# A four-part graph network: order of work at the ends of the attention layers, counts two steps ahead, and further unused matmuls

### What is the reference?

```python
def gat_layer(x, src, dst, W, a_src, a_dst, b):
    h = (x @ W).reshape(N, H, C)                        # H = 8, C = 8
    alpha_s = jnp.einsum('nhc,hc->nh', h, a_src)
    alpha_d = jnp.einsum('nhc,hc->nh', h, a_dst)
    e = jax.nn.leaky_relu(alpha_s[src] + alpha_d[dst], NEG_SLOPE)
    m = jax.ops.segment_max(e, dst, num_segments=N)
    ex = jnp.exp(e - m[dst])
    denom = jax.ops.segment_sum(ex, dst, num_segments=N)
    alpha = ex / (denom[dst] + 1e-16)
    out = jax.ops.segment_sum(h[src] * alpha[:, :, None], dst, num_segments=N)
    return out.reshape(N, H * C) + b
...
def _rgcn_conv(x, src, dst, edge_type, W_r, W_root, b):
    seg = dst * r + edge_type
    msg = x[src]
    agg = jax.ops.segment_sum(msg, seg, num_segments=n * r).reshape(n, r, d)
    cnt = jax.ops.segment_sum(jnp.ones((msg.shape[0],), x.dtype), seg, num_segments=n * r).reshape(n, r, 1)
    mean = agg / jnp.maximum(cnt, 1.0)
    out = jnp.einsum('nrd,rdk->nk', mean, W_r)
    return out + x @ W_root + b
...
    # last block
    x = agg + h
    x = jax.nn.relu(_bn(x @ W1 + b1, gamma1, beta1))
    x = jax.nn.relu(_bn(x @ W2 + b2, gamma2, beta2))
...
x = _layernorm(x + GAT3(x)); x = _layernorm(x + RGCN2(x)); x = _layernorm(x + GIN(x)); x = _layernorm(x + WGIN_BN2(x))
```

### Which lines change?

It has six parts. In the last iteration of an attention layer VectorE makes the one-hots of the ends and takes the first looked-up half before its scans, and TensorE turns the logits and the maxima between parts of the addition, with 6 in place of 12 zero matmuls behind. Behind the third attention layer three of four vector operations that split the RGCN weights go from GpSimd to VectorE, and residual and bias are added in one pass. The node features of an RGCN layer are split into bfloat16 parts in two sets (8 and 17 tiles), the first of which releases the products. In the first RGCN round the counts are looked up two halves ahead. Five unused matmuls stand before the last half but one of every round. In the batch norms 8 unused matmuls replace 10, 12 ahead of a wait replace 16 behind it, and 9 stand between the sums and the sums of squares.

```diff
 LOTS = (0, 13), (13, TILES)
+PLANES = (0, 8), (8, TILES)
 EIGHTS = (0, 8), (8, 16), (16, 24), (24, TILES)
...
         self.vec = signal(f"rel{l}_vec")
-        self.inp = signal("exp_in", l)
+        self.inp = signal("exp_in", len(PLANES) * l)
         self.xs, self.tr, self.xT = (signal("exp_" + k, TILES * l) for k in ("xs", "turned", "xT"))
...
-    for n, c in enumerate(w_halves):
-        pool.wait_ge(w_cast, n + 1)
-        pool.tensor_tensor(w_full[:, c], w_full[:, c], w_part[0][:, c], ALU.subtract).then_inc(w_rest, 1)
-    for n, c in enumerate(w_halves):
-        pool.wait_ge(w_cast, n + 3)
-        pool.tensor_tensor(w_part[2][0:D, c], w_full[0:D, c], w_part[1][0:D, c], ALU.subtract).then_inc(w_rest, 1)
+    pool.wait_ge(w_cast, 3)
+    pool.wait_ge(w_rest, 2)
+    c = w_halves[0]
+    pool.tensor_tensor(w_part[2][0:D, c], w_full[0:D, c], w_part[1][0:D, c], ALU.subtract).then_inc(w_rest, 1)
     for _, r in rels:
...
         def parts_out(t, zeroth=False):
+            if isinstance(t, int) and t == 2:
+                ex.inp.wait(act, 2)
             if not zeroth:
...
-        def add(i, a, h):
-            to = places(0, i * 2 + h)
+        def add(i, a, h, steps=range(HALF), to=None):
+            to = to or places(0, i * 2 + h)
             if h == 0:
...
                     turn_ends()
-            for k in range(HALF):
+            for k in steps:
                 s = h * HALF + k
...
                                 start=True, stop=True, skip_group_check=True)
-            if h == 1:
+            if h == 1 and s == RUN - 1:
                 ins.then_inc(r.summed.sem, 1)
+            return to
...
                 look(i * 2, 0)
-                add(i - 1, (b - 1) % 2, 1)
+                r.hot.wait(pe, i + 1)
                 turn_logits(i, b, j)
                 look(i * 2 + 1, 1)
+                to = add(i - 1, (b - 1) % 2, 1, range(3))
                 turn_maxima(i)
-                add_nothing(12)
+                add(i - 1, (b - 1) % 2, 1, range(3, HALF), to)
+                add_nothing(6)
                 return
...
             look(0, 0)
+            look(1, 1)
         with pe.Fori(0, LOADS // PARTS) as i:
...
                 if counting:
-                    look(i * PARTS + (b + 1), (b + 1) % 2)
+                    look(i * PARTS + (b + 2), b % 2)
                 add(i * PARTS + b, b % 2, b, i * (16 * HALF) + 16 * HALF)
         for half in range(LOADS - 1, HV):
-            if counting and half + 1 < HV:
-                look(half + 1, (half + 1) % 2)
+            if counting and half == LOADS - 1:
+                for h in range(half + 2, HV):
+                    look(h, h % 2)
             if half == LOADS - 1:
                 keep_busy(16)
+            if half == HV - 2:
+                keep_busy(5)
             if half == HV - 1:
...
         for half in range(LOADS - 1, HV):
+            if half == HV - 2:
+                keep_busy(5)
             if half == HV - 1:
...
         if l:
+            keep_busy(12)
             pe.wait_ge(scales_made, 1)
             pe.transpose(ps[0:D, 2, 0:P], st[:, 5, :], ident[:]).then_inc(scale_turned, 1)
-        keep_busy(16 if l else 10)
+        else:
+            keep_busy(8)
         project(3 + l, pj, w1 if l else y, D, also)
...
         add_columns(w1, 3)
+        keep_busy(9)
         for k in range(4):
...
-    def layernorm(n):
+    def layernorm(n, scaled=True):
...
         then(v.reciprocal(s[:, 2], s[:, 1]))
-        then(v.tensor_tensor(x[:], cent, s[:, 2].unsqueeze(2).broadcast_to(wide), ALU.mult))
+        if scaled:
+            then(v.tensor_tensor(x[:], cent, s[:, 2].unsqueeze(2).broadcast_to(wide), ALU.mult))
...
+            def hot_ends():
+                if not first:
+                    r.summed.wait(v, i - 1)
+                v.tensor_tensor(edge_hot[:, a], iota_ps.unsqueeze(1).broadcast_to([P, RUN, P]),
+                                node_sum[:, bass.ds(i * RUN, RUN)].unsqueeze(2).broadcast_to([P, RUN, P]),
+                                ALU.is_equal).then_inc(r.hot.sem, 1)
+
+            def take_looked(h):
+                r.looked.wait(v, i * 2 + (h + 1))
+                v.tensor_reduce(of_dst[:, h * HALF:(h + 1) * HALF, :], looked_ps.rearrange("p s (m c) -> p s c m", m=3),
+                                X, ALU.add).then_inc(r.of_dst.sem, 1)
+
+            if last:
+                hot_ends()
+                take_looked(0)
             r.logits_T.wait(v, i + 1)
...
                 relation_planes()
+            if r.layer == 2 and isinstance(i, int) and i == 1:
+                then(v.tensor_tensor(y[:], x[:], gat_bias[:, 2, :].unsqueeze(1).broadcast_to(wide), ALU.add))
             if isinstance(i, int) and i == SCAN:
...
             for h in range(2):
-                r.looked.wait(v, i * 2 + (h + 1))
-                v.tensor_reduce(of_dst[:, h * HALF:(h + 1) * HALF, :], looked_ps.rearrange("p s (m c) -> p s c m", m=3),
-                                X, ALU.add).then_inc(r.of_dst.sem, 1)
+                if h == 1 or not last:
+                    take_looked(h)
                 if not last:
...
                     turn_hot(r, i * 2 + (2 + h), h, nxt % ROWS, j * 2 + (nxt // ROWS + 1))
-                if h == 0:
-                    if not first:
-                        r.summed.wait(v, i - 1)
-                    v.tensor_tensor(edge_hot[:, a], iota_ps.unsqueeze(1).broadcast_to([P, RUN, P]),
-                                    node_sum[:, bass.ds(i * RUN, RUN)].unsqueeze(2).broadcast_to([P, RUN, P]),
-                                    ALU.is_equal).then_inc(r.hot.sem, 1)
+                    if h == 0:
+                        hot_ends()
...
         chain_sums(EARLY, STEPS, late_gains)
+        if r.layer == 2:
+            for n, c in enumerate(w_halves):
+                v.wait_ge(w_cast, n + 1)
+                v.tensor_tensor(w_full[:, c], w_full[:, c], w_part[0][:, c], ALU.subtract).then_inc(w_rest, 1)
...
         v.sem_inc(r.acc_read.sem, 1)
+        if r.layer == 2:
+            c = w_halves[1]
+            v.wait_ge(w_cast, 4)
+            v.tensor_tensor(w_part[2][0:D, c], w_full[0:D, c], w_part[1][0:D, c], ALU.subtract).then_inc(w_rest, 1)
         ex, exs = u[:, :, D:D + HEADS], u[:, :, D + HEADS:D + 2 * HEADS]
...
                 then(v.tensor_tensor(heads(w2), heads(w1), per(sm[4]), ALU.mult))
-                then(v.tensor_tensor(y[:], w2, gat_bias[:, r.layer, :].unsqueeze(1).broadcast_to(wide), ALU.add))
+                then(v.tensor_tensor(w1, w2, y[:], ALU.add))
         v.sem_inc(r.finished.sem, 1)
-    then(v.tensor_tensor(w1, x[:], y[:], ALU.add))
-    layernorm(1)
+    layernorm(1, scaled=False)
...
-        def body(half, slot, j, last=False):
+        def counted(half, slot, j, last=False):
             q = slot % 2
...
             v.wait_ge(rel_looked, half + 1)
-            if not (last and slot >= 2):
+            if not last:
                 turn_hot(r, half + 2, q, (slot + 2) % ROWS, j + (1 + (slot + 2) // ROWS))
...
+
+        def body(half, slot, j, last=False):
             if not (isinstance(half, int) and half < 2):
                 r.summed.wait(v, half - 1)
-            one_hots(half * HALF, q, count).then_inc(r.hot.sem, 1)
+            one_hots(half * HALF, slot % 2, count).then_inc(r.hot.sem, 1)
+            if not (last and slot >= 2):
+                counted(half + 2, (slot + 2) % ROWS, j + (slot + 2) // ROWS, last)
         turn_hot(r, 0, 0, 0, 1)
         turn_hot(r, 1, 1, 1, 1)
+        counted(0, 0, 0)
+        counted(1, 1, 0)
         quarters = HV // ROWS
...
         xin, mid, high, low = (y if r.layer else x)[:], x3[:, :, 0:D], x3[:, :, D:2 * D], x3[:, :, 2 * D:]
-        then(v.tensor_copy(high, xin))
-        then(v.tensor_tensor(w1, xin, high, ALU.subtract))
-        then(v.tensor_copy(mid, w1))
-        then(v.tensor_tensor(low, w1, mid, ALU.subtract))
-        v.sem_inc(ex_.inp.sem, 1)
+        for t0, t1 in PLANES:
+            c = lambda m: m[:, t0:t1, :]
+            if r.layer:
+                then(v.scalar_tensor_tensor(c(y), c(w1), 0.0, c(rest), ALU.max, ALU.add))
+            else:
+                then(v.tensor_tensor(c(x), c(w1), small[:, 2, t0:t1].unsqueeze(2).broadcast_to([P, t1 - t0, D]), ALU.mult))
+            then(v.tensor_copy(c(high), c(xin)))
+            then(v.tensor_tensor(c(w1), c(xin), c(high), ALU.subtract))
+            then(v.tensor_copy(c(mid), c(w1)))
+            then(v.tensor_tensor(c(low), c(w1), c(mid), ALU.subtract))
+            v.sem_inc(ex_.inp.sem, 1)
...
             counted_round(r)
-            then(v.scalar_tensor_tensor(y[:], w1, 0.0, rest, ALU.max, ALU.add))
         else:
...
             sum_round(r, count)
```

### What does the profiler show before the change?

How to read it: one execution, slowest core, us unless ns; L and a number is a source line. 1 busy time by engine, 2 the same in 40 slices (tenths; PEclk the granted TensorE clock), 3 DMA queues, 4 the chain that set the end, 5 groups by cost and what they waited for, 6 DMA issues and landing times.

```text
span 4176.6 us, 54898 instructions
## 1 busy us (share of the span) xinstructions
PE 2557.9 (61%) x15413; PEld 2209.5 (53%) x15451; DVE 2085.4 (50%) x4717; ACT 370.2 (9%) x1011; POOL 2648.6 (63%) x2751
## 2 busy tenths in 40 slices
PE   7678774666665666749444458633334666556666
PEld 5578763666654666624444444333333666456654
DVE  7555434334443333465556565422227666387743
ACT  1000000000000000035000004200000000000001
POOL 4777755777737777710777760377775777577771
PEclk7555555555565555569555559755556777677767
DMA  2222212222212222329422217511111111111110
GB/s 55 62 60 63 60 39 62 55 54 57 56 47 54 56 54 54 69 120 383 92 53 52 51 34 302 207 27 26 26 26 33 31 30 29 29 32 30 27 26 12
DMA packets 175237, 275.38 MB, mean 66 GB/s; under 512 B 88577, under 2 KB 91097, under 8 KB 162613
## 3 DMA queue, kind: packets, MB, share of 16 engines
q0 software_dynamic: 87552, 94.95, 12.6%
q1 hardware_dynamic: 85977, 177.49, 12.3%
q10 hardware_dynamic: 1584, 1.28, 0.2%
HBM read 161.45 MB, written 110.86 MB: 65 GB/s over the span
## 4 chain that ended last, share of the span: by engine, by line
POOL 58%; issue 20%; PE 15%; DVE 4%; DMA 2%; ACT 1%; POOLq 0%; SPq 0%; DVEq 0%; ACTq 0%
POOL ring L668 31%; POOL ring L650 24%; PE ps L1300 7%; POOL arena L650 3%; PE ps L1216 2%; PE ps L1150 2%; PE ps L980 1%; PE ps L985 1%; PE ps L969 1%; DMA ring<-x_table,idx_now 1%; PE ps L1152 1%; PE ps L1314 0%; DMA gat_nodes<-ends_table 0%; DMA ring<-rel_table,idx_now 0%; PE ps L959 0%
## 5 line engine op out<-in xcount | busy, mean ns | idle before, releaser
L650 POOL DMA_INDIRECT ring<-gat_table,idx_now x1120 | 1071.4, 957 | 404.7 <-issue 340.7
L1216 PE MATMUL ps<-ring,onehot 128*128 x3328 | 666.0, 383 | 941.1 <-DMA ring<-rel_table,idx_now 530.0
L1216 PEld LDWEIGHTS ps<-ring,onehot 128*128 128x128 f32 x3328 | 632.0, 292 | 980.5 <-issue 980.3
L668 POOL DMA_INDIRECT ring<-rel_table,idx_now x782 | 748.1, 957 | 593.4 <-ACT idx_now L876 356.0
L1150 PE MATMUL ps<-arena 128*128 128x80 f32 x2496 | 834.2, 438 | 62.4 <-issue 60.8
L668 POOL DMA_INDIRECT ring<-x_table,idx_now x694 | 662.6, 955 | 267.0 <-issue 208.8
L1150 PEld LDWEIGHTS ps<-arena 128*128 128x128 f32 x2496 | 661.7, 324 | 75.5 <-issue 75.0
L1152 PEld LDWEIGHTS ps<-pick_ends,arena 128*88 128x88 f32 x2496 | 502.6, 260 | 0.0
L1152 PE MATMUL ps<-pick_ends,arena 128*88 128x4 f32 (+1 forms) x2496 | 458.0, 254 | 0.0
L1564 DVE TENSOR_SCALAR onehot<-iota,node_of,count 128x128 f32<-128x128 f32 x832 | 224.0, 372 | 393.4 <-PE ps L1216 385.6
L1842 DVE TENSOR_SCALAR arena<-ps,tile_code 128x512 bf16<-128x512 f32 x550 | 367.1, 737 | 0.3 <-DVE gat_nodes L1872 0.2
(11 more groups left out here) (316 smaller groups left out, 2500.6 us busy)
## 6 DMA issues: line engine op xcount, KB each, us to landing
arena<-node_rows SPq DMA_DIRECT2D x208, 256.0 KB, 3.2
rel_table<-arena SPq DMA_DIRECT2D x48, 1056.0 KB, 4.0
rel_table<-arena SPq DMA_DIRECT2D x48, 1024.0 KB, 3.9
ring<-gat_table,idx_now POOLq DMA_INDIRECT x1120, 2.5
ring<-rel_table,idx_now POOLq DMA_INDIRECT x782, 2.4
ring<-x_table,idx_now POOLq DMA_INDIRECT x694, 2.4
arena<-in_L_gnn_W SPq DMA_DIRECT2D x4, 1040.0 KB, 8.6
gat_nodes<-ends_table SPq DMA_DIRECT2D x3, 1000.0 KB, 4.8
```

Source lines behind the costliest of these rows:

```text
L650: pool.indirect_dma_start(out=rows_at(r, i, b)[:, k, :], out_offset=None, in_=gat_table, in_offset=bass.IndirectOffsetOnAxis(ap=idx_now[:, ...
L668: pool.indirect_dma_start(out=rows[:, b * HALF + k, :], out_offset=None, in_=table, in_offset=bass.IndirectOffsetOnAxis(ap=idx_now[:, b, k ...
L1216: ins = pe.matmul(flat[:, bass.ds(to[k], D)], onehot[:, q, k, :], rows_flat[:, bass.ds(row[k], D)], start=False, stop=False, skip_group_ch ...
```

### What were the times without the change?

| | |
|---|---|
| time, median of 3 runs | 4178.83 us (4173.57 to 4180.07) |
| time of the profiled execution | 4178.87 us, span 4176.6 us |
| busy: TensorE, VectorE, ScalarE, GpSimd | 61%, 50%, 9%, 63% |
| granted TensorE clock, mean | 0.60 |
| chain that ended last | GpSimd 58%, issue 20%, TensorE 15%, VectorE 4% |
| gathers of one row set (attention; RGCN; the two others) | 1120 x 957 ns; 782 x 957 ns; 694 x 955 ns |
| GpSimd in the first RGCN round, 1988.97 to 2489 us | 391 gathers, 378.35 us busy |
| GpSimd in the second RGCN round, 2668 to 3147 us | 383 gathers, 362.18 us busy |

### What was predicted before the run?

GpSimd's gathers, one each 1.25 us, bound most of the span and stay; only serial stretches between rounds gain. Terms of 15, 10, 4, 1.8, 8, 3 and 0 us sum to 42 us: 4137 us, likely between 4124 and 4156.

### Did it help?

The kernel now needs 0.83% less time.

The changed kernel takes 4142.81 us (median of 4 runs, 4140.3 to 4149.65) against 4178.99 us on the same chip; the ratio is 0.9917, 95% interval 0.9904 to 0.993, or by this ratio 35 us less (29 to 40). The profiled execution took 4140.3 us, its span is 4138.1 us against 4176.6 us.

A forecast was written before the change was run, and what follows sets the result against it.

The forecast's parts named there:

- the ends of the attention layers: Ends of the three attention layers: 3.7 us of wait hidden behind the addition, half the zero matmuls dropped; 5 us each, 15 in all.
- What bounds the kernel: Whole span: mostly GpSimd issuing gathers, one each 1.25 us, none removed; only serial stretches between the rounds count in full.
- Into the relation tables: Before each table's first product: splitting 8 of 25 tiles first leaves 3 of 9.3 us; 5 us each, 10 in all.
- Behind the third attention layer: After that layer: two 4.3 us operations shrink, a 2.4 us weight operation joins VectorE; 4 us, plus 1.8 for a dropped pass.
- End of the first RGCN round: Last landing to reading of the sums: look-ups and counts done ahead cut 19 us to 10 or 11; 8 us.
- Batch norms and last sums: Batch norms: wait overlaps unused matmuls of 4.82 us, sums faster, 3 us; last round's 3 us return offset by other rounds.
- each of the other rounds' ends: Five extra matmuls cost 1 us in each other round where the clock is high, return 3 in the last; net 0.
- The rival: GpSimd's 2,600 gathers: moved vector work lengthens each by 22 ns, returning 57 us, for 4194 us; no chance given.

### Why was the prediction right in sum, and which of its terms were not?

The forecast was 4137 us, 42 us less, between 4124 and 4156 us; measured were 4142.81 us, 35 us less. The direction, the range and most of the mechanism held; the largest term, 15 us for the ends of the attention layers, was some 10 us too high, and the sum came near partly by luck, because other terms brought more than forecast. The main cause is the shorter way between the rounds of gathers at two places: from the third attention layer to the first relation table's round it fell from 193.6 to 181.4 us, and from the first RGCN round to the second from 180.8 to 168.4 us, together 24.7 us, while the seven rounds themselves stayed at 3455.1 and 3452.6 us. The change without its new unused matmuls took 26 us off (21 to 32), those matmuls alone 7 us (3 to 11).

**What bounds the kernel: right.** The prediction said that the gathers, one each 1.25 us, are untouched, and that only the stretches between rounds count. The round with the relation counts took 497.2 us before and 496.9 us after, and 497.9 us with the counts looked up one half ahead again, on a chip where two other kernels with two halves ahead took 497.6 and 497.8 us. So the look-up two halves ahead does nothing for its middle, as was said.

**Into the relation tables: right, 10 us forecast, 12.8 us measured.** The prediction said that only 8 of the 25 tiles of features need to be split ahead of the first product. With one set of 25 tiles in the changed kernel it was 11.2 and 10.8 us from the first pass to the first product, against 4.6 us each, and about 13 us of the kernel's gain were gone. The prediction took off 1.3 us for each table, as VectorE would come late to empty PSUM. That is not seen: over eight traces the tables took 146.3 us on average with one set and 146.2 us with two.

**Behind the third attention layer: right, 5.8 us forecast, about 7 us measured.** One pass of 1.83 us is gone. Two operations on 128x200 elements took 4.29 and 4.28 us beside GpSimd's vector work and take 0.37 us each without it, for which one weight operation joins VectorE. It was forecast at 2.4 us and took 3.25 us; it started 1.0 us before the end of GpSimd's last vector operation. With all weight operations put back on GpSimd the two took 4.29 and 4.28 us again, and the stretch from the reading of the sums to the reciprocal was 12.1 us instead of 7.0. In those runs each of the two VectorE operations ended within 0.3 us behind one of GpSimd's. The Trainium skill, GPSIMD Engine Reference, section Specifications, says that GpSimd's interfaces to SBUF are shared with VectorE, with contention for VectorE instructions that have two SBUF inputs; this trace agrees, with 4.29 us against 0.37 us.

**End of the first RGCN round: the place right, the size too high, 8 us forecast, 6.5 us in the trace.** The prediction said that, with look-ups and counts done ahead, the way from the last landing to the reading of the sums falls from 19 to 10 or 11 us. From the end of GpSimd's last gather instruction to the reading it was 20.9 us and is 14.4 us; the three other kernels with this order and these unused matmuls took 15.1 to 15.6 us, so the gain is 5.2 to 6.5 us. The step that missed is the start of the additions. From the first of them to the reading it was 18.9 us and is 8.8 us in all four, less than forecast. But TensorE comes to the first of them only 5.6 to 6.8 us behind the last gather, where it was 1.9 us, because a look-up of 2.16 us and 16 unused matmuls of 4.41 us now stand ahead of it. With the counts one half ahead again the way was 18.8 us, and without the new unused matmuls 17.9 us. So 3.0 to 4.4 us of it are the order, and 2.1 to 3.5 us come with the unused matmuls.

**Ends of the attention layers: the term that was mis-sized, 15 us forecast, 2.0 us in the trace, 4.7 us over five traces.** The prediction said that the scans and the one-hots, 3.7 us of wait, would be hidden behind the addition, and that six zero matmuls would be saved. Both happened. But the additions behind the turned logits ran at the lower of TensorE's two levels, 0.55 us for a pair of matmuls in place of 0.29 us; the granted clock of the third layer's stretch from the copy of the last logits to the last addition was 0.75 before and 0.64 after. It fell between 1765 and 1767 us, behind a wait of 1.54 us for the last gather that ended at 1764.96 us; the old order had the addition there. The zero matmuls behind which the last additions run fast are half as many, and the clock fell again before these additions were through.

The end of a layer goes from the round's last GpSimd instruction to the last store of the ends. In the trace of the changed kernel the three ends took 83.2 us together, against 85.2. In four other kernels with the same new order they took 75.0, 76.5, 84.6 and 81.4 us, and in a second one with the old order 84.4 us. So the order is worth 4.7 us on average of five, between nothing and 10. All of it lies in the first two layers, 25.7 and 26.1 us on average against 29.3 and 29.2; the third took 28.3 us against 26.3 in the old order, so there the new order lost 2 us; the granted clock from 4 us ahead of it to its end was 0.50 to 0.64, against 0.71. Why the third layer differs stays open.

With seven zero matmuls in that wait the three ends took 71.9 us, the clock in the third 0.83, nearly all pairs there 0.29 us up to the last seven, which took 0.55 us: 13 us less than before, near the forecast of 15. That kernel took 45 us off (38 to 52). The prediction allowed for the clock with 1 us a layer, and the clock took most of the gain. That the wait itself makes the clock fall is not shown, as it also fell in the middle of additions; that with more zero matmuls at this place it stays up longer is, in the three layers of one trace.

**Batch norms and last sums: 3 us forecast for all unused matmuls, 7 us (3 to 11) measured alone.** The forecast had 1 us of cost in each of the other rounds' ends. In the first RGCN round they brought a gain instead, and in the two stretches behind the next rounds the trace of the changed kernel has 1.7 us more, that of the kernel with these matmuls alone 0.5 us more. These two stretches took 29.1 to 36.4 and 27.0 to 33.2 us over eight kernels, so such a cost can't be read from them. The stretch from the last gather to the end fell from 90.1 to 80.1 us. Of this, the sums of squares went from 4.72 and 5.82 us to 3.01 and 3.02 us, and 4.8 us behind the scale's transpose became 2.6 us ahead of it, overlapped with its wait. The 10 us are luck: the six kernels with these instructions, one trace each, took 80.1, 85.4, 76.7, 95.5, 86.9 and 85.3 us, 85.0 on average, since in some executions the products of a group in the projections took 1.90 us in place of 1.03. The two with the old numbers took 90.1 and 91.1 us, both with fast projections. So the unused matmuls are worth 5.6 us here on average. The sums of squares took 2.74 to 3.02 us in all six, and five of the six had slow projections; that the new numbers make these slow is not shown by two traces with the old ones.

**The sum.** 4.7, 12.8, 7, about 6 and 5.6 us make 36 us, near the 35 us measured. Against the forecast of 42 us the ends of the attention layers gave 10 us less and the end of the first RGCN round 2 us less; the entries into the tables, the third layer and the batch norms gave 6 to 7 us more.

**The rival did not come.** GpSimd's gathers lengthened by moved vector work would have cost 57 us. They took 957 and 956 ns on average.

### What carries over to other kernels?

Where one engine's issue bounds the long stages, add up only what lies between them, and read each such stretch as a chain: splitting the first operand in two sets and moving vector work off the engine that shares an interface gave what their rows said or more. When work is taken out from between the last additions, look also at what then stands ahead of the first of them. When matmuls are moved behind a wait, price them at the lower clock, and fill the wait itself with unused ones before counting on the gain. A serial tail that depends on the clock varied by 19 us here, more than the change was worth in it, so judge it on several executions, not on one trace.

### What did the runs show of the hardware?

- The same instructions in the last stretch, 85 us on average, took from 76.7 to 95.5 us in six kernels, one trace each. All of the difference is in TensorE lines at either level of the clock, such as 1.03 or 1.90 us for one group of products. The Trainium skill, TensorE: Matmul & The Clock Gate, section "What's actually happening", says that the number of slow matmuls at the start of a kernel differs between runs of the same kernel; these traces show such a spread at the end of a kernel, between kernels that share the instructions of this stretch.
- A VectorE operation of 0.37 us, started beside a GpSimd tensor operation of 4.3 us, took 4.29 us: it ended only 0.2 us behind GpSimd's, and so did the next one, of 4.28 us. This fits an operation that waits for the whole instruction rather than one that is merely slowed. Beside GpSimd's work the reading of the sums, which has one input in PSUM, took 2.50 us, as it did without.
- TensorE's clock also fell with TensorE busy throughout: in the third attention layer of the changed kernel the granted clock was 1.00 from 1777 to 1779 us and 0.50 from 1781 to 1783 us, in the middle of the same additions, with TensorE busy for all of both.
